# Members transposed by matmuls in column tiles of 32, and a changed split of rows

## Chip, core and metric

One kernel on one core of a Trainium2 chip. The metric is the device time of one execution in microseconds. TensorE (PE in the profile) multiplies matrices, VectorE (DVE) and GpSimd (POOL) multiply element by element, ScalarE (ACT) copies and applies functions, SyncE (SP) issues transfers.

## What is computed

512 groups of 48 persons each. Every pair of persons of a group (1128 pairs) gives an element-wise product of two rows of 256 numbers; a small network weighs each pair, and the products are pooled:

```python
v = person_embed[group]                       # 512 x 48 x 256
iu, ju = np.triu_indices(G, k=1)              # 1128 pairs
e = v[:, iu, :] * v[:, ju, :]
h = sigmoid(einsum('bpd,dh->bph', e, W1) + b1)        # 30 hidden
a = sigmoid(einsum('bph,ho->bpo', h, W2) + b2)[..., 0]
a_hat = softmax(a, axis=1)
second = einsum('bpd,bp,d->b', e, a_hat, p)
return sigmoid(first + second) * 2.0 - 1.0
```

All numbers are fp32. `first` is a sum of one gathered number per person.

## The kernel before

Four groups make a *quad*; 128 quads are worked through in order, and 8 quads make a *block* (BLOCK). Two quads (8 groups, 384 persons) share three gathered tiles of 128 persons each: `gathered`, two slots of three tiles. GpSimd issues the gathers (L312).

For each quad:

- TensorE transposes the members (`transpose_quad`, L537): for each half of the 256 numbers one piece of 128 persons and one of 64, four transposes with the identity over the whole array. The result `members` (PSUM, two slots) has the numbers on the partitions and 192 persons in a row. It is done two quads ahead.
- ScalarE copies it to `ringed` in SBUF (L688, L689).
- The pairs of a group are laid out as a ring: 42 of the 48 members (RN) give 20 rows of 42 products and a half row. VectorE does the first rows of a quad (L463 the first 11, L466 the half row, L469 the rest up to `rows_dve(quad)`), GpSimd does the others (L343). ROWS_DVE, indexed by the quad's place in its block, says how many VectorE takes; ROWS_DVE_LAST does so for the last four quads. A row is 336 elements on each partition.
- TensorE multiplies the products by the weights, in column tiles: the array is used as four tiles of 32 columns, one per group of the quad (`make_scores`, L551, two halves of 431 pairs). The other 6 members (XH) are not multiplied pair by pair: ScalarE scales the weights by them (`scale_weights`, L698, a block ahead), and TensorE multiplies the ring by these (`make_member_scores`, L563, column tiles too). `make_gates` (L575) is the second layer for the quad before, again in column tiles.
- In some quads TensorE also transposes a piece of the next heads (`transpose_heads`, L544): four pieces a block, two of 128 and two of 64 persons.
- ScalarE takes tanh of the scores (L738) and of by_member (L740); SyncE stores them (L282), and every fourth quad's gates in 12 pieces (L295).

The order on TensorE within a quad is written out by hand: first half of the scores (waits for VectorE's first rows), gates of the quad before, members of quad + 2 (waits for VectorE's last rows, and the gather), second half of the scores (waits for GpSimd's rows), by_member, heads. `pairs` and `score` have two slots, so VectorE and GpSimd start on a quad when the scores of two quads before are done and its `ringed` is there. Near the end SyncE loads the stored rows back (L265, L279), and the last sums are made.

A matmul on fp32 shows in the trace as two MATMUL records with a weight load (PEld) each; a transpose shows as one.

Of the kernel before, what the change touches and what calls it, by code (L numbers as in the profile page):

```python
# [3 lines left out]


def group_scores_program(nc, r_group, table, p, w1, b1, w2, b2, sum_rows, gate_rows, out):

# [20 lines left out]
    P = 128  # L30

    B, G = r_group.shape
# [14 lines left out]
    QB = 4  # L47
    QUADS = B // QB
    CT = P // QB
# [23 lines left out]
    OWN = 2  # L73
    FIRST_SCALINGS = (SCALINGS // 2, SCALINGS * 3 // 4, SCALINGS)
    ROWS_FIRST = -(-BANK // RN)
    ROWS_DVE = (15, 15, 15, 16, 15, 15, 15, 15)
    ROWS_DVE_LAST = (15, 14, 14, 13)
    GATE_STRIDE = CT // QB
    GATE_ROWS = max(SEGS, STEP)
# [10 lines left out]
    assert GATE_ROWS <= GATE_STRIDE and REST * PACK == P and BLOCKS % PACK == 0 and P == QB * BG and 2 * FG * PAIRS + MEMBER + 2 * BANK <= CH * HEAD_ROWS * CT  # L90
    assert ROWS_FIRST < min(ROWS_DVE + ROWS_DVE_LAST) and max(ROWS_DVE) < ROWS and FETCH_EARLY < QUADS - STEP

    def rows_dve(quad):
        return ROWS_DVE[quad % BLOCK] if quad < QUADS - STEP else ROWS_DVE_LAST[quad % STEP]

# [16 lines left out]
    with ExitStack() as ctx:  # L112
        def sb(name, shape, dt=F32):
            return ctx.enter_context(nc.sbuf_tensor(name, shape, dt))

        def psum(name, shape):
            return ctx.enter_context(nc.psum_tensor(name, shape, F32))
# [4 lines left out]
        ident = sb("ident", [P, P])  # L122
# [27 lines left out]
        gathered = sb("gathered", [P, 2, GT, D + 2])  # L150
        heads_rows = sb("heads_rows", [P, 2, 2, D + 2])
# [18 lines left out]
        members = psum("members", [P, 2, 512])  # L170
        score = psum("score", [P, 2, 2, 512])
        by_member = psum("by_member", [P, 512])
# [57 lines left out]
        with nc.Block() as block:  # L230
# [292 lines left out]
            def _(pe):  # L523
                pe.wait_ge(s_ident, 1)

                def transpose_quad(quad):
                    o = quad // 2
                    slot = o % 2
                    if quad % 2 == 0:
                        pe.wait_ge(s_gath_even[slot], 16 * (GT - 1) * (o // 2 + 1))  # L530
                        parts = ((0, 0, P, 0), (1, 0, HALF_TILE, P))
                    else:
                        pe.wait_ge(s_gath_odd[slot], 16 * (o // 2 + 1))
                        parts = ((2, 0, P, HALF_TILE), (1, HALF_TILE, P, 0))
                    for c in range(CH):
                        for j, p0, p1, col in parts:
                            last = nc.tensor.transpose(members[:, quad % 2, c * QB * G + col:c * QB * G + col + p1 - p0],  # L537
                                                       gathered[p0:p1, slot, j, c * P:(c + 1) * P], ident[p0:p1, p0:p1])
                    last.then_inc(s_members, 1)

                def transpose_heads(block, c, j, col):
                    rows = HEAD_TILES[j][1] - HEAD_TILES[j][0]
                    r0, slot = (REST * (block % PACK), block // PACK % 2) if j else (0, block % 2)
                    return nc.tensor.transpose(by_member[:, col:col + rows],  # L544
                                               heads_rows[r0:r0 + rows, slot, j, c * P:(c + 1) * P],
                                               ident[r0:r0 + rows, r0:r0 + rows])

                def make_scores(quad, s):
                    for c in range(CH):
                        for t in range(QB):  # L550
                            last = nc.tensor.matmul(score[CT * t:CT * (t + 1), quad % 2, s, 0:BANK], weights[:, c, :],  # L551
                                                    pairs[:, quad % 2, c, t, s * BANK:(s + 1) * BANK],
                                                    start=(c == 0), stop=(c == CH - 1))
                    return last
# [42 lines left out]
                for k, rows in enumerate((rows_of_persons, rows_neg)):  # L597
                    for h in range(2):
                        last = nc.tensor.transpose(members[:, 1, (2 * k + h) * IH:(2 * k + h + 1) * IH], rows[:, h, :],
                                                   ident[0:IH, 0:IH])  # L600
                last.then_inc(s_rowsT, 1)
                transpose_quad(0)
                pe.wait_ge(s_gath_heads[0], 16)
                pe.wait_ge(s_gath_rest[0], 16)
                for c, j in HEAD_PIECES:
                    last = transpose_heads(0, c, j, c * HEAD_ROWS + HEAD_TILES[j][0])
# [6 lines left out]
                for quad in range(QUADS):  # L613
                    block, at = divmod(quad, BLOCK)
# [3 lines left out]
                    last = make_scores(quad, 0)  # L618
# [20 lines left out]
                    last = make_member_scores(quad)  # L639
                    if heads_with(quad):  # L640
                        later, c, j = heads_with(quad)
# [3 lines left out]
                        last = transpose_heads(later, c, j, MEMBER)  # L645
# [4 lines left out]
                for j in range(GT):  # L650
                    last = nc.tensor.matmul(members[:, 1, 0:2 * STEPS], group_of[:, j, :], firsts[:, j:TILE_ROWS:GT],
                                            start=(j == 0), stop=(j == GT - 1))
                last.then_inc(s_by_oct, 1)
                for s in range(SEGS):
# [9 lines left out]
                                 stop=True).then_inc(s_totalT, 1)  # L664
# [135 lines left out]
```

## Time and profile before

| | us |
|---|---|
| three runs before, median | 778.89 |
| lowest, highest | 776.59, 779.79 |
| the profiled execution | 778.72 |
| its span, first to last instruction | 777.0 |
| PE busy | 748.9 (96%) |
| DVE busy | 747.8 (96%) |
| ACT busy | 683.9 (88%) |
| POOL busy | 673.0 (87%) |

The time holds a little more than the span. Busy shares are averages over a start, blocks that look alike, and a tail. On the chain that ended last, 47% of the span are scores (L551), 17% by_member, 14% members and 8% gates of TensorE.

### The profile page before, as it was taken

How to read it: one execution, taken by the hardware profiler on the slowest of the kernel's cores; microseconds unless marked ns; L12 is line 12 of the kernel's file. 1: busy time of each engine (PE TensorE's matmuls, PEld its weight loads, DVE VectorE, ACT ScalarE, POOL GpSimd, SP SyncE). 2: the span in 40 equal slices, each digit the busy share in tenths (PEclk: the TensorE clock that was granted, in tenths of full speed). 3: DMA queues.
4: the chain of work that ended last, by engine and by line, in shares of the span. 5: the costliest groups of instructions: out<-in, count | busy, mean ns of one | idle time of the engine just before them, and what ended most of it. 6: DMA issues, size and time to landing. Idle time of an engine off the chain costs nothing.

```text
span 777.0 us, 43869 instructions
## 1 busy us (share of the span) xinstructions
PE 748.9 (96%) x19976; PEld 428.5 (55%) x19976; DVE 747.8 (96%) x441; ACT 683.9 (88%) x1675; POOL 673.0 (87%) x362
## 2 busy tenths in 40 slices
PE   4899999999999999999999999999999999999997
PEld 1454555555555555555556555555555555555553
DVE  6998999999999999999999999999999999999997
ACT  3999999898989899999999999899998999999644
POOL 7988898988888888998889898898888989889875
PEclk9999999999999999999999999999999999999998
DMA  4232323323232322423223332332223223232622
GB/s 54 49 49 39 54 45 50 51 43 48 45 59 42 50 46 39 62 46 47 47 43 54 48 52 48 47 50 45 49 44 54 48 43 53 41 50 48 181 61 60
DMA packets 25593, 40.55 MB, mean 52 GB/s; under 512 B 16764, under 2 KB 17008, under 8 KB 25408
## 3 DMA queue, kind: packets, MB, share of 16 engines
q0 software_dynamic: 10368, 28.55, 24.7%
q1 hardware_dynamic: 13592, 9.19, 4.3%
q8 instruction: 157, 2.57, 1.4%
q14 instruction: 28, 0.23, 0.1%
q10 hardware_dynamic: 1448, 0.01, 0.1%
HBM read 33.17 MB, written 4.48 MB: 48 GB/s over the span
## 4 chain that ended last, share of the span: by engine, by line
PE 87%; ACT 8%; DMA 2%; issue 2%; SPq 1%; POOL 0%; DVE 0%; DVEq 0%; ACTq 0%
PE score L551 47%; PE by_member L563 17%; PE members L537 14%; PE gates_of L575 8%; ACT scaled L698 5%; PE by_member L544 2%; ACT hidden L738 1%; DMA scaled<-sum_rows 1%; SPq L295 1%; DMA heads_rows<-in_table_dram,heads_idx 1%; ACT hidden L740 0%; ACT ringed L688 0%; DMA raw_soon<-in_r_group_dram 0%; POOL gathered L312 0%; DMA gate_rows<-gates 0%
## 5 line engine op out<-in xcount | busy, mean ns | idle before, releaser
L463 DVE TENSOR_TENSOR pairs<-members,ringed 128x3696 f32<-128x3696 f32 x128 | 512.3, 4002 | 17.6 <-ACT ringed L689 8.1
L343 POOL TENSOR_TENSOR pairs<-ringed 128x1680 f32<-128x1680 f32 (+2 forms) x128 | 453.8, 3546 | 46.7 <-PE score L551 36.1
L551 PE MATMUL score<-pairs,weights 128*32 128x431 f32 x4096 | 428.8, 533 | 1.4 <-issue 1.2
L698 ACT ACTIVATE scaled<-heads,weights 128x192 f32<-128x192 f32 (+1 forms) x992 | 418.4, 617 | 0.0
L312 POOL DMA_INDIRECT gathered<-in_table_dram,person_idx x186 | 180.5, 970 | 37.8 <-issue 30.9
L469 DVE TENSOR_TENSOR pairs<-members,ringed 128x1344 f32<-128x1344 f32 (+2 forms) x128 | 202.1, 1579 | 0.0
L563 PEld LDWEIGHTS by_member<-ringed,scaled 128*32 128x32 f32 x12288 | 158.4, 110 | 73.7 <-issue 62.7
L551 PEld LDWEIGHTS score<-pairs,weights 128*32 128x32 f32 x4096 | 114.8, 109 | 133.1 <-issue 117.7
L563 PE MATMUL by_member<-ringed,scaled 128*32 128x47 f32 (+4 forms) x12288 | 164.8, 205 | 6.5 <-ACT scaled L698 3.1
L738 ACT ACTIVATE hidden<-score,bias 128x862 f32<-128x862 f32 x127 | 125.5, 988 | 32.6 <-PE score L551 27.7
L537 PE MATMUL members<-ident,gathered 128*128 128x128 f32 (+1 forms) x512 | 128.4, 302 | 5.7 <-DMA gathered<-in_table_dram,soon_idx 3.8
L575 PEld LDWEIGHTS gates_of<-hidden,gate_w 128*32 128x32 f32 x2976 | 77.7, 109 | 53.9 <-issue 46.6
L537 PEld LDWEIGHTS members<-ident,gathered 128*128 128x128 f32 (+1 forms) x512 | 70.5, 138 | 66.1 <-issue 7.4
L575 PE MATMUL gates_of<-hidden,gate_w 128*32 128x94 f32 x2976 | 87.4, 244 | 0.5 <-issue 0.5
L740 ACT ACTIVATE hidden<-by_member,bias 128x267 f32<-128x267 f32 x127 | 61.7, 486 | 27.6 <-PE by_member L563 13.8
L688 ACT COPY ringed<-members 128x384 f32<-128x384 f32 x128 | 66.3, 518 | 8.8 <-PE members L537 8.8
L466 DVE TENSOR_TENSOR pairs<-members,ringed 128x168 f32<-128x168 f32 x128 | 41.2, 322 | 0.0
L689 ACT COPY ringed<-members 128x160 f32<-128x160 f32 x128 | 37.7, 295 | 0.0
L544 PE MATMUL by_member<-ident,heads_rows 128*128 128x128 f32 x64 | 19.4, 307 | 1.9 <-DMA heads_rows<-in_table_dram,heads_idx 1.9
L683 ACT COPY firsts_table<-gathered 128x6 f32<-128x6 f32 x64 | 14.6, 229 | 6.2 <-PE members L537 6.2
L326 POOL DMA_INDIRECT heads_rows<-in_table_dram,heads_idx x16 | 15.6, 978 | 4.9 <-issue 4.3
L750 ACT ACTIVATE gates<-gates_of,bias 128x376 f32<-128x376 f32 x31 | 17.9, 577 | 0.0
(88 smaller groups left out, 88.6 us busy)
## 6 DMA issues: line engine op xcount, KB each, us to landing
gate_rows<-gates SPq DMA_DIRECT2D x372, 5.9 KB
gathered<-in_table_dram,person_idx POOLq DMA_INDIRECT x186, 3.8
sum_rows<-hidden SPq DMA_DIRECT2D x124, 17.6 KB
scaled<-gate_rows SPq DMA_DIRECT2D x1, 1692.0 KB, 9.4
scaled<-sum_rows SPq DMA_DIRECT2D x1, 1692.0 KB, 13.8
scaled<-gate_rows SPq DMA_DIRECT2D x1, 493.5 KB, 4.2
scaled<-sum_rows SPq DMA_DIRECT2D x1, 493.5 KB, 6.1
heads_rows<-in_table_dram,heads_idx POOLq DMA_INDIRECT x24, 4.2
```

The lines of the kernel that those rows point to most:

```text
L312: nc.gpsimd.indirect_dma_start(gathered[:, o % 2, j, :], None, table[:, :], bass.IndirectOffsetOnAxis(ap=idx, axis=0)).then_inc(done[o % 2 ...
L343: nc.gpsimd.tensor_tensor(rows_of(quad, k0, ROWS + 1 - k0), repeated(ringed[:, quad % STEP, :, XH:G], ROWS + 1 - k0), ring_from(quad, k0, ...
L463: nc.vector.tensor_tensor(rows_of(quad, 1, ROWS_FIRST), repeated(here[:, :, XH:G], ROWS_FIRST), ring_from(quad, 1, ROWS_FIRST), ALU.mult). ...
L469: nc.vector.tensor_tensor(rows_of(quad, k0, nk), repeated(here[:, :, XH:G], nk), ring_from(quad, k0, nk), ALU.mult).then_inc(s_edve, 1)
L537: last = nc.tensor.transpose(members[:, quad % 2, c * QB * G + col:c * QB * G + col + p1 - p0], gathered[p0:p1, slot, j, c * P:(c + 1) * P ...
L551: last = nc.tensor.matmul(score[CT * t:CT * (t + 1), quad % 2, s, 0:BANK], weights[:, c, :], pairs[:, quad % 2, c, t, s * BANK:(s + 1) * B ...
L563: last = nc.tensor.matmul(by_member[CT * t:CT * (t + 1), col:col + G - 1 - a], scaled_w[:, block % 2, c, a * BG + QB * at + t, :], ringed[ ...
L575: nc.tensor.matmul(gates_of[CT * j:CT * (j + 1), at:at + QUARTER], gate_w[:, s, :], hidden[:, quad % 2, pair:pair + QUARTER], start=(s == ...
L688: nc.scalar.copy(ringed[:, quad % STEP, :, 0:G], here)
L698: last = nc.scalar.activation(to, by, ACT.Copy, scale=weights[:, c, h:h + 1])
L738: nc.scalar.activation(by_ring, score[:, slot, :, 0:BANK], ACT.Tanh, bias=bias1[:, :]).then_inc(s_read, 1)
L740: last = nc.scalar.activation(here[:, 0:MEMBER], by_member[:, 0:MEMBER], ACT.Tanh, bias=bias1[:, :])
```

## The change

The members and the heads are transposed by ordinary matmuls. The gathered rows are the weights, 32 columns of them at a time, each for its own column tile; the columns p0 to p1 of the identity are the moving operand, over all 128 partitions, and pick the persons. Each whole-array transpose becomes four matmuls. The helper writes `to[x:x+32]`, so the result lies where it lay. In ROWS_DVE quad 3 of a block goes from 16 to 15 rows for VectorE, and quad 4 from 15 to 14. GpSimd does what is left of the 20. The first transposes of the program, of the index rows, stay as they are.

```diff
-    ROWS_DVE = (15, 15, 15, 16, 15, 15, 15, 15)
+    ROWS_DVE = (15, 15, 15, 15, 14, 15, 15, 15)
...
+                def transpose(to, rows, p0, p1):
+
+                    for x in range(0, P, CT):
+                        last = nc.tensor.matmul(to[x:x + CT, :], rows[:, x:x + CT], ident[:, p0:p1], start=True, stop=True)
+                    return last
+
...
                     for c in range(CH):
                         for j, p0, p1, col in parts:
-                            last = nc.tensor.transpose(members[:, quad % 2, c * QB * G + col:c * QB * G + col + p1 - p0],
-                                                       gathered[p0:p1, slot, j, c * P:(c + 1) * P], ident[p0:p1, p0:p1])
+                            at = c * QB * G + col
+                            last = transpose(members[:, quad % 2, at:at + p1 - p0], gathered[:, slot, j, c * P:(c + 1) * P],
+                                             p0, p1)
                     last.then_inc(s_members, 1)
...
-                    return nc.tensor.transpose(by_member[:, col:col + rows],
-                                               heads_rows[r0:r0 + rows, slot, j, c * P:(c + 1) * P],
-                                               ident[r0:r0 + rows, r0:r0 + rows])
+                    return transpose(by_member[:, col:col + rows], heads_rows[:, slot, j, c * P:(c + 1) * P], r0, r0 + rows)
```

On TensorE, from the first half of quad 1's scores to the second, before the change (`x8`: so many matmuls in a row):

```order
L551 MATMUL score<-pairs,weights 32x431 x8
L575 MATMUL gates_of<-hidden,gate_w 32x94 x12
L537 MATMUL members<-ident,gathered 128x128
L537 MATMUL members<-ident,gathered 128x64
L537 MATMUL members<-ident,gathered 128x128
L537 MATMUL members<-ident,gathered 128x64
L551 MATMUL score<-pairs,weights 32x431 x8
```

and at the same place after it:

```order
L559 MATMUL score<-pairs,weights 32x431 x8
L583 MATMUL gates_of<-hidden,gate_w 32x94 x12
L532 MATMUL members<-ident,gathered 32x128 x4
L532 MATMUL members<-ident,gathered 32x64 x4
L532 MATMUL members<-ident,gathered 32x128 x4
L532 MATMUL members<-ident,gathered 32x64 x4
L559 MATMUL score<-pairs,weights 32x431 x8
```

The place is the same; four matmuls of 32 columns stand for each one of 128, and their neighbours have the same shape now.

On GpSimd, quads 2 to 5, before (the multiplications of quads 3 and 4 are the second and third; 210 is 5 rows of 42, 168 is 4):

```order
L343 TENSOR_TENSOR pairs<-ringed 128x8x210
L312 DMA gathered<-in_table_dram,person_idx 128x258
L326 DMA heads_rows<-in_table_dram,heads_idx 128x258
L343 TENSOR_TENSOR pairs<-ringed 128x8x168
L312 DMA gathered<-in_table_dram,person_idx 128x258 x2
L333 DMA heads_rows<-in_table_dram,heads_idx 128x258
L343 TENSOR_TENSOR pairs<-ringed 128x8x210
L312 DMA gathered<-in_table_dram,person_idx 128x258
L343 TENSOR_TENSOR pairs<-ringed 128x8x210
```

and after:

```order
L346 TENSOR_TENSOR pairs<-ringed 128x8x210
L315 DMA gathered<-in_table_dram,person_idx 128x258
L329 DMA heads_rows<-in_table_dram,heads_idx 128x258
L346 TENSOR_TENSOR pairs<-ringed 128x8x210
L315 DMA gathered<-in_table_dram,person_idx 128x258 x2
L336 DMA heads_rows<-in_table_dram,heads_idx 128x258
L346 TENSOR_TENSOR pairs<-ringed 128x8x252
L315 DMA gathered<-in_table_dram,person_idx 128x258
L346 TENSOR_TENSOR pairs<-ringed 128x8x210
```

Nothing moved past anything: the multiplications of quads 3 and 4 have one row more each (210 for 168, 252 for 210).

## Rows read from the trace of the kernel before

**Rows 1.** Busy time by engine in stretches of the span; PEclk is the granted clock

```profile
core 0: us, PE busy (x) PEld busy (x) DVE busy (x) ACT busy (x) POOL busy (x), PEclk, DMA share, GB/s
20.00:40.00 20.00, 17.01 (x354) 8.57 (x358) 18.49 (x10) 20.00 (x65) 17.94 (x12) 0.91 0.30 51
...
390.00:690.00 300.00, 298.70 (x8131) 172.18 (x8134) 295.47 (x157) 276.71 (x675) 266.68 (x139) 1.00 0.30 48
```

**Rows 2.** Timeline of TensorE, quads 64 to 72: start, us, engine, line, operation

```profile
400.23 0.68 PE L575 MATMUL gates_of<-hidden,gate_w 128*32 128x94 f32 x24
400.84 0.99 PE L537 MATMUL members<-ident,gathered 128*128 128x128 f32 x4
401.77 1.65 PE L551 MATMUL score<-pairs,weights 128*32 128x431 f32 x16
403.24 1.14 PE L563 MATMUL by_member<-ringed,scaled 128*32 128x47 f32 x96
404.22 1.65 PE L551 MATMUL score<-pairs,weights 128*32 128x431 f32 x16
405.66 0.70 PE L575 MATMUL gates_of<-hidden,gate_w 128*32 128x94 f32 x24
...
432.17 1.42 PE L563 MATMUL by_member<-ringed,scaled 128*32 128x47 f32 x96
433.52 0.27 PE L544 MATMUL by_member<-ident,heads_rows 64*128 64x64 f32 x1
...
447.38 0.99 PE L537 MATMUL members<-ident,gathered 128*128 128x128 f32 x4
```

**Rows 3.** Timeline of VectorE, quads 66 to 68

```profile
403.56 4.01 DVE L463 TENSOR_TENSOR pairs<-members,ringed 128x3696 f32<-128x3696 f32 x1
...
409.19 4.00 DVE L463 TENSOR_TENSOR pairs<-members,ringed 128x3696 f32<-128x3696 f32 x1
...
415.16 4.00 DVE L463 TENSOR_TENSOR pairs<-members,ringed 128x3696 f32<-128x3696 f32 x1
```

**Rows 4.** Timeline of GpSimd, quads 66 to 69 and 125

```profile
403.87 3.62 POOL L343 TENSOR_TENSOR pairs<-ringed 128x1680 f32<-128x1680 f32 x1
407.64 0.98 POOL L312 DMA_INDIRECT gathered<-in_table_dram,person_idx  x1 [0.16 <-issue]
...
409.90 2.86 POOL L343 TENSOR_TENSOR pairs<-ringed 128x1344 f32<-128x1344 f32 x1
...
415.46 0.95 POOL L333 DMA_INDIRECT heads_rows<-in_table_dram,heads_idx  x1 [0.30 <-issue]
416.43 3.62 POOL L343 TENSOR_TENSOR pairs<-ringed 128x1680 f32<-128x1680 f32 x1
...
421.21 3.62 POOL L343 TENSOR_TENSOR pairs<-ringed 128x1680 f32<-128x1680 f32 x1
...
746.06 4.34 POOL L343 TENSOR_TENSOR pairs<-ringed 128x2016 f32<-128x2016 f32 x1 [2.86 <-PE score L551]
```

**Rows 5.** Waits of GpSimd, 60 to 735 us: total, times, longest

```profile
POOL pairs L343 <- PE score L551: 29.4, 42, 1.1
...
POOL pairs L343 <- ACT ringed L689: 6.0, 7, 2.1
```

**Rows 6.** Timeline of GpSimd: multiplications of quads 16, 112 and 120

```profile
112.25 3.61 POOL L343 TENSOR_TENSOR pairs<-ringed 128x1680 f32<-128x1680 f32 x1
...
670.35 3.62 POOL L343 TENSOR_TENSOR pairs<-ringed 128x1680 f32<-128x1680 f32 x1
...
715.55 3.60 POOL L343 TENSOR_TENSOR pairs<-ringed 128x1680 f32<-128x1680 f32 x1
```

**Rows 7.** Timelines of TensorE and ScalarE in the tail, quads 120 to 122

```profile
724.28 1.65 PE L551 MATMUL score<-pairs,weights 128*32 128x431 f32 x16
...
736.18 0.53 PE L537 MATMUL members<-ident,gathered 128*128 128x128 f32 x2 [1.06 <-issue]
...
740.51 0.98 ACT L738 ACTIVATE hidden<-score,bias 128x862 f32<-128x862 f32 x1 [3.09 <-DMA sum_rows<-hidden]
```

**Rows 8.** Gathers on the page, part 6: times, us from issue to landing

```profile
gathered<-in_table_dram,person_idx POOLq DMA_INDIRECT x186, 3.8
```

**Rows 9.** Groups by line and form: by_member's weight loads

```profile
L563 PEld LDWEIGHTS by_member<-ringed,scaled 128*32 128x32 f32 x12288 | 158.4, 110 | 73.7 <-issue 62.7 <-ACT scaled L698 7.7
```

## The prediction

> **What bounds the kernel now.** Start with the busy time of the engines in stretches. In the middle of the kernel TensorE (PE), VectorE (DVE), ScalarE and GpSimd (POOL) are busy 298.7, 295.5, 276.7 and 266.7 of 300 us, at full granted clock [rows 1]. Four engines are that close, so shares decide nothing: each engine's cycle over one block of 8 quads has to be summed, and the longest sum binds. The stages of a quad on TensorE, start to start, come from its timeline [rows 2]: gates 0.61 (400.23 to 400.84), members 0.93, second half of the scores 1.47, by_member 0.98, first half of the scores 1.44. That makes 5.43 us, with no wait in it. The members of the block's first and of the next block's first quad start at 400.84 and 447.38, so a block takes 46.54 us. Of it 8 x 5.43 = 43.44 are those stages; the other 3.10 are four head pieces (an estimate: some 1.2, from the 0.27 that one is busy [rows 2]) and some quads whose by_member takes 1.35 in place of 0.98, with no releaser shown. TensorE is never idle: it binds.
>
> VectorE behind it: a quad of 15 rows takes 5.63 when nothing holds it (403.56 to 409.19), one of 16 rows 5.97 [rows 3]. A block of seven and one is 45.4 us. It loses the remaining 1.1 to waits.
>
> GpSimd next [rows 4]: start to start, a multiplication of 5 rows with one gather takes 4.78 (416.43 to 421.21), with two 6.03 (403.87 to 409.90), and each further gather 1.25 (0.95 and 0.30 before it). The odd quads have two gathers, the even ones one; quad 2 of a block has one more for the heads, quad 3 of every second block one more. With 4 rows in quad 3 it takes 6.53 with three gathers, so 5.28 with two. A block: quads 0, 4, 6 at 4.78, quads 1, 2, 5, 7 at 6.03, quad 3 at 5.28 or 6.53, in sum 43.7 or 45.0. GpSimd has slack, and the waits say the same: 29.4 us for scores and 6.0 for ringed between 60 and 735 us [rows 5]. Nearly all of that is TensorE being late.
>
> **The change, part by part.** *Gates and members on TensorE.* Before, gates (32 columns of the array) are followed by four transposes over the whole array, and those by scores in column tiles again. Now all of it is in column tiles. To price a stream of such matmuls I divide a stage by the columns that one column tile gets: by_member 0.98 us for 2 x 267 columns is 1.84 ns a column, the scores 1.47 for 2 x 431 are 1.71. Gates have 3 x 94 = 282 columns, which at those prices are 0.48 to 0.52; they take 0.61 where whole-array transposes follow. So about 0.1 us of that stage is the passage into the other shape [rows 2]. The Trainium skill (TensorEngine Tiling (Array Packing), Key Properties) says that changing the tiling mode, not just the tile, drains TensorE; this trace agrees with that by those 0.1 us. By that rule gates fall to 0.50; without it they would stay at 0.61 and the gain below would be 0.25 a quad and not 0.36, at the same time for the kernel, since another engine is then the longest either way.
>
> The members as matmuls: per quad 2 x (128 + 64) = 384 columns in each tile. At 1.71 and 1.84 ns they are 0.66 to 0.71; at the price of gates with everything in it (0.61 / 282 = 2.16 ns) 0.83. I take 0.68, since by_member has as short steps and also loads new weights for each. Gates I take at 0.50. The two together go from 1.54 to 1.18 (bounds 1.14 and 1.44): 0.36 less per quad. The four head pieces of a block have as many columns as one quad's members, so they save about one such 0.25 more. TensorE also gets more instructions: 156 matmuls in a quad before [rows 2] and 184 after, each with a weight load. If the long by_members come from feeding the queue, they grow with it, by some 0.3 a block. TensorE's block: 46.5 - 2.9 - 0.25 + 0.3 = 43.7 us; at the high end of the price 46.5 - 0.8 + 0.3 = 46.0.
>
> *Rows.* DVE's table goes from 16 to 15 rows in quad 3 and from 15 to 14 in quad 4. A row is 5.97 - 5.63 = 0.34 us there; DVE's block goes from 45.4 to 44.7. GpSimd gets two more rows a block, not one: 4 to 5 in quad 3 and 5 to 6 in quad 4. A row of it is 3.62 - 2.86 = 0.76 in the one pair of its rows and 4.34 - 3.62 = 0.72 in the other [rows 4]. Its block: quad 3 becomes 6.03 or 7.28, quad 4 5.50, in sum 4.78 x 2 + 5.50 + 6.03 x 4 + 6.03 or 7.28 = 45.2 or 46.5, mean 45.8.
>
> *ScalarE* keeps its work, 276.7 of 300 us, or 42.9 us in a block of 46.5.
>
> **So the bound moves.** TensorE 43.7, DVE 44.7, ScalarE 42.9, GpSimd 45.8: GpSimd becomes the longest, 0.7 under today's 46.5. But its start is not what ends the quad today. It ends the multiplication of quad 120 at 715.55 + 3.60 = 719.15, and the scores that need it start at 724.28 [rows 6, 7]: 5.1 us in which TensorE is behind. Once GpSimd binds, those scores start as it ends, and that slack is gained too. It takes some blocks in which GpSimd falls behind DVE by 45.8 - 44.7 = 1.1 each.
>
> GpSimd's chain: in the start ScalarE binds (busy 20.00 of 20 us in the stretch from 20 to 40 [rows 1]), and its work stays, so I leave the start as it is: GpSimd begins quad 16 at 112.25 [rows 6]. Then twelve blocks, six of 45.2 and six of 46.5: 550.2, so quad 112 starts at 662.4 (now 670.35). Block 14 has no gathers for heads: 45.2 - 1.25 = 43.95, but DVE's 44.7 is longer there; GpSimd is behind, so its own sum counts: quad 120 at 706.4, its end at 710.0, and the scores at 710.1 where they start at 724.28 now: 14.2 us less. Can its gathers feed it? They land 3.8 us after issue [rows 8]; the last of two is issued 5.05 after its multiplication starts (3.62 + 0.16 + 0.98 + 0.30), so it lands 2.8 after the next one starts, and the transposes (0.68) still fit before that one ends at 3.6. This is just enough and no more.
>
> *The tail* after those scores takes 777.0 - 724.28 = 52.7. It hangs on transfers: ScalarE waits 3.09 us for a store that stands behind the loads of earlier rows [rows 7]. They start as the scores of quad 120 are through, so they move with them. Inside the tail two stages of gates and members are on the path (0.7), and a stall of 1.06 without releaser before 736.18 loses its place. I take 51.9, with 51 to 54 as bounds, since more instructions to fetch beside those loads may cost as well.
>
> Sum: span 710.1 + 51.9 = 762.0. The profiled execution was 778.72 for a span of 777.0, so 1.7 more: **763.7 us**; it lies 0.2 under the median of 778.89.
>
> **Rivals.**
> (A) *The forecast*, 759 to 769: the low end if the tail takes 51 and the blocks before quad 16 give 3 us as well, the high end if the tail takes 54 and GpSimd still waits 3 us in all. For it: TensorE's margin under GpSimd is 2.1 us a block, so the price of members may be anything up to 0.94 without effect.
> (B) *GpSimd is longest but does not run free.* Four engines stand within 3 us a block, and the gathers land just in time. If a quarter to a third of today's 35.4 us of waits stays, it costs 9 to 12: 770 to 775. Against it: DVE has 1.1 us a block in hand and can run 5 us ahead.
> (C) *No gain.* Members at 0.95 to 1.05 bring TensorE's block to 45.9 to 46.7: 774 to 781. For it: transposes cost about that today (0.93), and nothing says yet that matmuls with gathered rows as weights are cheaper. Against it: it needs 2.6 ns a column, more than any row has.
> (D) *Slower.* What is transposed is now the weights. by_member's loads are 110 ns each [rows 9] and hide behind other tiles' matmuls. If loads of members are not drawn ahead, because each comes right behind a wait, eight rounds of a load (0.11) and a stream (about 0.09) make 1.6 in place of 0.68: a block of 43.7 + 7.4 = 51.1, 4.6 over today's, and over 15 blocks 69 us: about 848. It decides from 1.04 us for members (46.5). Against it: the same column tiles take 96 loads in 0.98 us in by_member. The Trainium skill (Perfetto Trace Analysis, Transposes) says to write logical transposes as transposes and not as standard matmuls, since they skip the arithmetic. Followed here, that rule gives a slower kernel; no row shows it, and the present transposes take 0.93 for 384 columns, which is dearer than the 1.84 ns a column of ordinary ones.
> (E) *The change is only a move of rows*, since transposes come out equal and TensorE stays the bound: that is (C) with its time.
>
> **Numbers.** A 0.62, B 0.18, C and E 0.11, D 0.06, and 0.03 for less than 759. About 0.5%, 3.9 us, is what a measurement tells from no change: faster means under 775.0. Faster 0.62 + 0.18 + 0.03 = 0.83, the same 0.11, slower 0.06. The range takes A and most of B: 759 to 773.
>
> **What would show it.** The profile after should show: members at 0.66 to 0.75 from their start to the next scores, and gates at 0.50; TensorE idle before second-half scores, released by pairs of GpSimd; GpSimd's waits for scores down from 29.4 to under 5; a period of about 45.8 per block; DVE now waiting for scores; quad 120's multiplication at about 706. It would be wrong if TensorE is still without idle time (C, D), or if GpSimd keeps waiting for ringed or scores (B), and the tail if its stalls without releaser grow beyond 2 us.

## The result, and the profile after

The changed kernel takes 807.34 us (805.53 to 811.13) where the kernel before takes 779.34: ratio 1.0373, 95% interval 1.0329 to 1.0418. It is slower by 3.7%. I had forecast 763.7, with 759 to 773 as range, and gave "slower" 0.06. Its profiled execution has a span of 803.5 us, at a mean granted clock of 0.993 (0.995 before).

First the same stretch as in [rows 1], busy time by engine in the middle of the changed kernel:

```profile
core 0: us, PE busy (x) PEld busy (x) DVE busy (x) ACT busy (x) POOL busy (x), PEclk, DMA share, GB/s
390.00:690.00 300.00, 280.84 (x9413) 195.72 (x9408) 282.34 (x151) 266.37 (x651) 267.70 (x136) 1.00 0.27 48
```

TensorE is busy 280.8 us where it was 298.7. VectorE fell from 295.5 to 282.3. Nobody is full now. The timeline of TensorE in the changed kernel, against [rows 2]:

```profile
398.93 0.50 PE L583 MATMUL gates_of<-hidden,gate_w 128*32 128x94 f32 x11
400.51 0.44 PE L583 MATMUL gates_of<-hidden,gate_w 128*32 128x94 f32 x11 [1.08 <-issue]
...
402.82 0.97 PE L571 MATMUL by_member<-ringed,scaled 128*32 128x47 f32 x66
404.07 0.47 PE L571 MATMUL by_member<-ringed,scaled 128*32 128x43 f32 x28 [0.28 <-issue]
...
411.19 0.38 PE L583 MATMUL gates_of<-hidden,gate_w 128*32 128x94 f32 x8
411.94 0.54 PE L583 MATMUL gates_of<-hidden,gate_w 128*32 128x94 f32 x16 [0.37 <-issue]
...
417.28 0.68 PE L583 MATMUL gates_of<-hidden,gate_w 128*32 128x94 f32 x24
417.77 0.85 PE L532 MATMUL members<-ident,gathered 128*32 128x128 f32 x32
418.43 1.64 PE L559 MATMUL score<-pairs,weights 128*32 128x431 f32 x16
```

Two things are to be seen. The last three rows give the stages: gates 0.49 us (417.28 to 417.77), members 0.66 (to 418.43). Over quads 10 to 117 of this trace the medians are the same, 0.49 and 0.66. These are the two prices that I had worked out, 0.50 and 0.68. The rows above show what I had not: in the middle of a stage, between two matmuls that wait for nothing, TensorE stands still for 0.3 to 1.1 us, and the releaser is "issue", which means none that the profile shows. I call such a wait a stall.

The sum of these waits, between 60 and 735 us: matmuls of TensorE that waited without releaser (total, times, longest), in the kernel before

```profile
PE by_member L563 <- issue: 1.8, 5, 0.4
PE members L537 <- issue: 0.8, 1, 0.8
PE gates_of L575 <- issue: 0.5, 2, 0.3
```

and in the changed one:

```profile
PE by_member L571 <- issue: 19.9, 42, 1.0
PE members L532 <- issue: 9.2, 19, 1.2
PE gates_of L583 <- issue: 9.1, 12, 1.1
PE score L559 <- issue: 2.6, 7, 0.8
```

3.1 us have become 40.8. GpSimd still waits, as the same view of the changed kernel says, and TensorE hardly ever waits for it (last row), so it never became the bound:

```profile
POOL pairs L346 <- ACT ringed L697: 22.1, 26, 2.2
...
POOL pairs L346 <- PE score L559: 12.8, 17, 1.4
...
PE score L559 <- POOL pairs L346: 0.4, 1, 0.4
```

Where do the stalls stand? Here are rows of TensorE's weight loads in the changed kernel, around three stalls:

```profile
398.93 0.28 PEld L583 LDWEIGHTS gates_of<-hidden,gate_w 128*32 128x32 f32 x7
400.51 0.23 PEld L583 LDWEIGHTS gates_of<-hidden,gate_w 128*32 128x32 f32 x11 [1.29 <-issue]
...
404.08 0.34 PEld L571 LDWEIGHTS by_member<-ringed,scaled 128*32 128x32 f32 x27 [0.41 <-issue]
...
424.52 0.14 PEld L583 LDWEIGHTS gates_of<-hidden,gate_w 128*32 128x32 f32 x2 [1.14 <-issue]
```

And the stretches from one stall to the next, with the number of weight loads in each (the x behind PEld):

```profile
399.30:403.70 4.40, 3.32 (x134) 2.77 (x128) 3.54 (x4) 3.53 (x10) 3.37 (x4) 1.00 0.25 52
403.70:411.50 7.80, 7.52 (x264) 5.01 (x253) 7.42 (x4) 7.18 (x20) 6.30 (x3) 1.00 0.17 35
411.50:423.40 11.90, 11.38 (x385) 7.36 (x382) 11.90 (x7) 10.72 (x27) 10.94 (x7) 1.00 0.36 52
```

Every load has a matmul, so 128, 253 and 382 loads are 256, 506 and 764 instructions; with the few semaphore waits between them that is one, two and three times 256. Counted over the whole trace (weight loads, matmuls and semaphore waits of TensorE in the order of their starts), 72 of the 80 stalls between 60 and 735 us, with 39.2 of the 40.8 us, stand at instruction 193 or 194 after a multiple of 256, in by_member, members, gates and scores alike. I call such a place a border. Not every border has a stall, and in the kernel before only 3 of the 8 stalls stand at one. The row of the instruction queue, from part 3 of the pages (packets, MB, share of the transfer engines), tells what comes in pieces of 256. Before:

```profile
q8 instruction: 157, 2.57, 1.4%
```

After:

```profile
q8 instruction: 188, 3.08, 1.5%
```

TensorE has 2 x 24,008 matmul and load records in the changed kernel and 2 x 19,976 in the one before: 255 and 254 for each packet. A packet is 256 instructions of TensorE, in 16,384 bytes. So the first reading was: TensorE runs out of instructions at the border of a packet. It has 368 a quad now and had 312.

The times of the packets in the same trace bear this out. Each of the 72 stalls ends 1.19 to 1.60 us after a packet of this queue has ended. Between two borders the queue starts exactly one packet there: the next never starts before a border is passed. A packet takes 0.97 us (median), and from its end to the start of the next it is never under 2.29 us, so two starts are never closer than 3.25 us. The changed kernel has one every 3.97 us (median), the kernel before one every 4.62.

Where did the 26.5 us of span come from? Here are GpSimd's multiplications of quads 16, 112 and 120, the counterpart of [rows 6]:

```profile
114.08 3.61 POOL L346 TENSOR_TENSOR pairs<-ringed 128x1680 f32<-128x1680 f32 x1 [0.49 <-PE score L559]
...
690.45 3.62 POOL L346 TENSOR_TENSOR pairs<-ringed 128x1680 f32<-128x1680 f32 x1 [0.59 <-PE score L559]
...
737.96 3.62 POOL L346 TENSOR_TENSOR pairs<-ringed 128x1680 f32<-128x1680 f32 x1 [0.75 <-PE score L559]
```

The start is 1.8 later, a block of 8 quads takes (690.45 - 114.08) / 12 = 48.03 us where it took 46.51 (18.3 in twelve blocks), block 14 costs 2.3 more, and the tail 803.5 - 737.96 = 65.5 where it was 61.5. In the tail the stalls are the longest, while the stored rows are loaded back. The first row is the second half of quad 120's scores, which began at 747.56; both stalls stand at borders:

```profile
747.60 1.94 PE L559 MATMUL score<-pairs,weights 128*32 128x431 f32 x15
...
758.49 0.86 PE L571 MATMUL by_member<-ringed,scaled 128*32 128x44 f32 x35 [2.86 <-issue]
...
773.82 0.39 PE L571 MATMUL by_member<-ringed,scaled 128*32 128x43 f32 x20 [1.76 <-issue]
```

### The profile page after: what moved, and what is told of

It reads as the page before. It is cut to its first block, busy times and chain, and to the rows that moved or that the text cites. A ratio compares the mean times of both kernels' runs of the same rounds, so it can differ in the third digit from the quotient of the medians.

```text
span 803.5 us, 51933 instructions
## 1 busy us (share of the span) xinstructions
PE 728.7 (91%) x24008; PEld 497.3 (62%) x24008; DVE 739.2 (92%) x441; ACT 683.5 (85%) x1675; POOL 695.9 (87%) x362
## 4 chain that ended last, share of the span: by engine, by line
PE 82%; issue 7%; ACT 7%; DMA 2%; SPq 1%; POOL 1%; DVE 0%; DVEq 0%; ACTq 0%; POOLq 0%
PE score L559 43%; PE by_member L571 19%; PE members L532 11%; PE gates_of L583 8%; ACT scaled L706 5%; PE by_member L532 2%; ACT hidden L746 1%; DMA scaled<-sum_rows 1%; SPq L298 1%; DMA heads_rows<-in_table_dram,heads_idx 1%; POOL pairs L346 0%; ACT hidden L748 0%; ACT ringed L696 0%; DMA raw_soon<-in_r_group_dram 0%; POOL gathered L315 0%
## 5 line engine op out<-in xcount | busy, mean ns | idle before, releaser
L346 POOL TENSOR_TENSOR pairs<-ringed 128x1680 f32<-128x1680 f32 (+1 forms) x128 | 476.9, 3726 | 50.3 <-PE score L559 24.3
L559 PE MATMUL score<-pairs,weights 128*32 128x431 f32 x4096 | 452.0, 531 | 5.3 <-issue 3.8
L571 PEld LDWEIGHTS by_member<-ringed,scaled 128*32 128x32 f32 x12288 | 180.4, 110 | 87.4 <-issue 65.2
L559 PEld LDWEIGHTS score<-pairs,weights 128*32 128x32 f32 x4096 | 155.1, 110 | 112.6 <-issue 100.2
L571 PE MATMUL by_member<-ringed,scaled 128*32 128x45 f32 (+4 forms) x12288 | 189.1, 206 | 29.5 <-issue 25.2
L472 DVE TENSOR_TENSOR pairs<-members,ringed 128x1344 f32<-128x1344 f32 (+1 forms) x128 | 191.5, 1496 | 0.0
L532 PE MATMUL members<-ident,gathered 128*32 128x128 f32 (+1 forms) x4096 | 127.7, 249 | 14.7 <-issue 10.5
L532 PEld LDWEIGHTS members<-ident,gathered 128*32 128x32 f32 x4096 | 109.8, 111 | 22.7 <-issue 20.4
L583 PE MATMUL gates_of<-hidden,gate_w 128*32 128x94 f32 x2976 | 99.7, 246 | 12.2 <-issue 10.0
L532 PE MATMUL by_member<-ident,heads_rows 128*32 128x64 f32 (+1 forms) x512 | 24.2, 260 | 1.4 <-DMA heads_rows<-in_table_dram,heads_idx 1.4
```

What stands on the lines that cost most here:

```text
L346: nc.gpsimd.tensor_tensor(rows_of(quad, k0, ROWS + 1 - k0), repeated(ringed[:, quad % STEP, :, XH:G], ROWS + 1 - k0), ring_from(quad, k0, ...
L472: nc.vector.tensor_tensor(rows_of(quad, k0, nk), repeated(here[:, :, XH:G], nk), ring_from(quad, k0, nk), ALU.mult).then_inc(s_edve, 1)
L532: last = nc.tensor.matmul(to[x:x + CT, :], rows[:, x:x + CT], ident[:, p0:p1], start=True, stop=True)
L571: last = nc.tensor.matmul(by_member[CT * t:CT * (t + 1), col:col + G - 1 - a], scaled_w[:, block % 2, c, a * BG + QB * at + t, :], ringed[ ...
L583: nc.tensor.matmul(gates_of[CT * j:CT * (j + 1), at:at + QUARTER], gate_w[:, s, :], hidden[:, quad % 2, pair:pair + QUARTER], start=(s == ...
```

## The experiments

All ratios are against runs of the kernel before on the same chip. "Stalls" is the sum of TensorE's matmul waits without releaser from 60 to 735 us, as in the rows above. Instructions a quad are TensorE's matmul records and weight loads, without the heads (which add little). ROWS_DVE is the new one in the change, rows_only, no_gathers, spread and tiles_few_gates_rows, 15 everywhere in few_gates_15, and the old one in the others.

| kernel | transposes | instr. a quad | packets | stalls us | time us | ratio (95%) |
|---|---|---|---|---|---|---|
| before | whole array | 312 | 157 | 3.1 | 778 to 781 | 1 |
| the change | tiles of 32 | 368 | 188 | 40.8 | 807.3 | 1.037 (1.033 to 1.042) |
| rows_only | whole array | 312 | 157 | 4.0 | 785.7 | 1.009 (1.006 to 1.011) |
| tiles_only | tiles of 32 | 368 | 188 | 56.2 | 816.8 | 1.048 (1.040 to 1.055) |
| whole_matmul | whole array, matmul | 320 | 161 | 0.3 | 796.1 | 1.021 (1.017 to 1.026) |
| tiles64 | tiles of 64 | 336 | 170 | 8.9 | 789.5 | 1.015 (1.010 to 1.020) |
| short_added | whole array | 376 | 188 | 15.7 | 831.7 | 1.068 (1.063 to 1.074) |
| long_added | whole array | 328 | 164 | 1.2 | 814.5 | 1.048 (1.045 to 1.051) |
| before_few_gates | whole array | 276 | 139 | 3.9 | 793.4 | 1.021 (1.018 to 1.025) |
| tiles_few_gates | tiles of 32 | 332 | 171 | 18.8 | 771.3 | 0.991 (0.988 to 0.994) |
| few_gates_again | tiles of 32 | 332 | 171 | 15.9 | 774.6 | 0.992 (0.990 to 0.994) |
| few_gates_short | tiles of 32 | 396 | 202 | 48.2 | 856.7 | 1.099 (1.096 to 1.102) |
| few_gates_long | tiles of 32 | 348 | 178 | 8.7 | 798.6 | 1.023 (1.021 to 1.026) |
| no_gathers | tiles of 32 | 368 | 188 | 39.5 | 780.2 | 1.000 (0.997 to 1.003) |
| spread | tiles of 32 | 368 | 188 | 41.8 | 819.0 | 1.050 (1.047 to 1.052) |
| spread_few_gates | tiles of 32 | 332 | 171 | 11.0 | 790.2 | 1.013 (1.010 to 1.015) |
| tiles_few_gates_rows | tiles of 32 | 332 | 171 | 15.6 | 779.1 | 0.999 (0.997 to 1.001) |
| few_gates_15 | tiles of 32 | 332 | 171 | 18.2 | 778.6 | 0.997 (0.995 to 0.999) |

**rows_only** and **tiles_only** take the change apart.

```diff
-    ROWS_DVE = (15, 15, 15, 16, 15, 15, 15, 15)
+    ROWS_DVE = (15, 15, 15, 15, 14, 15, 15, 15)
```

> The kernel before with the new ROWS_DVE alone; transposes stay over the whole array. Theory F (the change lost its time because TensorE gets more instructions than its instruction fetch brings: 16 KB packets of 256, 157 before and 188 after, and stalls at every 256th instruction): instructions are as before, so no such stalls, 774 to 784 us. Theory R (the rows are the loss, GpSimd's two more a block stall the others): 795 or more.

> The changed kernel with the old ROWS_DVE. Theory F: the whole loss is here, 800 to 812 us, with TensorE's idle time without releaser as in the changed kernel. Theory R: 765 to 780.

rows_only has 785.7 us, 0.9% slower and 1.7 over what I expected; tiles_only has 816.8 (5 over). The transposes carry the loss. The split of rows costs 0.9% on the kernel before. With the transposes in tiles the new split has the lower ratio (1.037 against 1.048), but the two intervals touch, so a gain from it isn't shown.

**whole_matmul**: is it ordinary matmuls as such? (Old ROWS_DVE.)

```diff
-                    for x in range(0, P, CT):
-                        last = nc.tensor.matmul(to[x:x + CT, :], rows[:, x:x + CT], ident[:, p0:p1], start=True, stop=True)
-                    return last
+                    return nc.tensor.matmul(to[:, :], rows[:, :], ident[:, p0:p1], start=True, stop=True)
```

> Old ROWS_DVE; each transpose is one ordinary matmul over the whole array (128 weight columns), so members and heads have 2 matmul records and 2 weight loads for one before: 328 instructions of TensorE a quad, where before has 312 and the change 368. Theory F: near the kernel before in stalls; the stage itself is four passes of 192 columns twice (0.64 us) plus passages and loads, 0.9 to 1.2 us, so 778 to 795 us. Theory M (ordinary matmuls as transposes are what stalls, by their loads of gathered rows): 800 or more, with idle time next to members.

(The 328 in it should be 320: members have 8 instructions before and 16 here.) 796.1 us, one over the range for the count of instructions and under 800, and no stalls (0.3 us). Its members take 1.04 us in place of 0.93, and the passages between shapes stay:

```profile
402.28 0.67 PE L581 MATMUL gates_of<-hidden,gate_w 128*32 128x94 f32 x24
402.88 1.10 PE L531 MATMUL members<-ident,gathered 128*128 128x128 f32 x8
403.92 1.65 PE L557 MATMUL score<-pairs,weights 128*32 128x431 f32 x16
```

Ordinary matmuls with gathered rows as weights don't stall by themselves, here with 128 columns of weights at a time.

**short_added** and **long_added**: is it the number of instructions? Both add matmuls to the kernel before, whose results nobody uses, ahead of the members. They were meant to cost TensorE about the same time, in 64 and in 16 instructions.

```diff
+                        for k in range(4):
+                            for t in range(QB):
+                                nc.tensor.matmul(members[CT * t:CT * (t + 1), quad % 2, 508:512], weights[:, k % CH, :],
+                                                 ident[:, 0:4], start=True, stop=True)
                         transpose_quad(quad + 2)
```

```diff
+                        for t in range(QB):
+                            nc.tensor.matmul(members[CT * t:CT * (t + 1), quad % 2, 292:512], weights[:, 0, :],
+                                             pairs[:, quad % 2, 0, t, 0:220], start=True, stop=True)
                         transpose_quad(quad + 2)
```

> The kernel before with 16 matmuls of 4 columns, in column tiles, before the members of each quad (into unused columns of members, result not used): 64 instructions more a quad, 376 in all, and about 0.2 to 0.35 us of work. Theory F: stalls as in the changed kernel on top of the work, 820 to 850 us, TensorE's idle time without releaser at least 50 us, at every 256th instruction. Theory M or R: only the work, 0.2 to 0.35 x 126, so 800 to 822 us, with no growth of idle time.

> The kernel before with 4 matmuls of 220 columns in column tiles at the place of short_added's 16 of 4 columns, result not used: about the same time on TensorE (0.37 us a quad; the 16 took 0.38), but 16 instructions more a quad and not 64. short_added gave 831.7. Theory F: work alone, 0.38 less the 0.12 that gates lose, 0.26 x 126 = 33 us, and no stalls: 805 to 816 us. Theory W (it is only the work, not the number of instructions): the same as short_added, 826 to 836.

831.7 and 814.5 us: both within what the count of instructions says, though 17 us between them for 48 instructions is not much, and the stalls of short_added (15.7) are under the 50 I had expected. The 17 us understate it: from the start of the gates to the second half of the scores, a quad takes 1.92 us (median) in long_added and 1.82 in short_added, so the long ones are 0.10 us more work and the faster kernel. The stalls look like those of the change, and 15.1 of the 15.7 us stand at borders; in short_added:

```profile
402.96 0.39 PE L634 MATMUL members<-ident,weights 128*32 128x4 f32 x26
404.06 0.24 PE L634 MATMUL members<-ident,weights 128*32 128x4 f32 x6 [0.71 <-issue]
```

**tiles64**: fewer and larger tiles.

```diff
-                    for x in range(0, P, CT):
+                    for x in range(0, P, 2 * CT):
```

(and the slices of 2 * CT with it; old ROWS_DVE)

> Old ROWS_DVE; transposes by matmuls in two column tiles of 64: 336 instructions a quad where the change has 368 and whole_matmul 328. The stage in theory 1.0 us at most (two streams in parallel, four passes: 0.64 and passages). Theory F: stalls between those of whole_matmul and of tiles_only: 785 to 800 us. Theory M (column tiling as such stalls): 805 or more.

789.5 us, within the range from the count: 170 packets, stalls of 8.9, of which 4.8 at borders. A side reading: gates before members take 0.61 (403.79 to 404.40) as in [rows 2], since tiles of 64 beside tiles of 32 are another shape too:

```profile
403.79 0.68 PE L583 MATMUL gates_of<-hidden,gate_w 128*32 128x94 f32 x24
404.40 0.89 PE L532 MATMUL members<-ident,gathered 128*64 128x128 f32 x16
```

**tiles_few_gates** and **before_few_gates**: take instructions away elsewhere. The gates of a quad come from 3 matmuls of 376 columns in place of 12 of 94; each third of the pairs has its own column tile, and four quads accumulate in one place. The result's stores follow the new layout. It costs more columns (376 for 282 in a tile) and 36 instructions less. The transposes of tiles_few_gates are those of the change, its ROWS_DVE the old one.

```diff
-                    at = quad % STEP * QUARTER
                     for s in range(SEGS):
-                        for j in range(QB):
-                            pair = s * SEG + j * QUARTER
-                            nc.tensor.matmul(gates_of[CT * j:CT * (j + 1), at:at + QUARTER], gate_w[:, s, :],
-                                             hidden[:, quad % 2, pair:pair + QUARTER], start=(s == 0), stop=(s == SEGS - 1))
+                        nc.tensor.matmul(gates_of[CT * s:CT * (s + 1), 0:SEG], gate_w[:, q, :],
+                                         hidden[:, quad % 2, s * SEG:(s + 1) * SEG], start=(q == 0), stop=(q == STEP - 1))
...
-                                part = quad_rows[:, s * SEG:(s + 1) * SEG].rearrange("t (j w) -> j t w", w=QUARTER)
-                                sp.dma_start(part, gates[s:P:GATE_STRIDE, step % 2, qq * QUARTER:(qq + 1) * QUARTER]
+                                sp.dma_start(quad_rows[:, s * SEG:(s + 1) * SEG],
+                                             gates[CT * s + qq:CT * (s + 1):GATE_STRIDE, step % 2, :]
                                              ).then_inc(s_gateout[step % 2], 16)
```

> Transposes in column tiles of 32 as in the change, old ROWS_DVE, but gates by 3 matmuls of 376 columns (one column tile for each third of the pairs, accumulated over four quads, as the last quads do it) and not 12 of 94: 332 instructions a quad, gates 0.16 us longer. Theory F: the stalls at every 256th instruction nearly vanish and the gain of the transposes is seen: 765 to 782 us. Theory M: still 800 or more, since the transposes are the same.

> The kernel before with those 3 matmuls of gates: 276 instructions a quad, gates 0.16 us longer. Theory F: the long by_member stages (1.35 for 0.98 us, without releaser) become fewer, which gives back some 0.15 us a quad: 770 to 788 us. If they are not from instruction fetch: work alone, 0.16 x 126 = 20 us, so 795 to 802.

771.3 us for tiles_few_gates: 45 us under tiles_only, with more work on TensorE and the same transposes, and 0.9% under the kernel before. The stalls fell from 56.2 to 18.8. before_few_gates has 793.4, neither of its two ranges, 1.6 under the second. On a kernel with hardly any stalls the rearranged gates are a loss of 2%, most of it their own stage: 0.75 us a quad for 0.64, some 14 us of the 15. So the gain of the other is not the gates' own. And the long by_members stayed: from first to last matmul 1.09 us (mean) where the kernel before has 1.10. So on the whole they don't come from the number of instructions.

**few_gates_short** and **few_gates_long** repeat the pair of added matmuls there, where the kernel is near its limit; **few_gates_again** is the control.

> tiles_few_gates once more, as control of the three beside it and of its gain: 0.991 of the kernel before was measured, so 0.985 to 0.997, or 768 to 777 us.

> tiles_few_gates with 16 matmuls of 4 columns before the members (results unused): 396 instructions a quad, 0.38 us more work. Theory F (number of instructions): stalls above those of the changed kernel, 845 to 880 us. Theory W (work alone): 0.38 x 126 = 48 us, 805 to 822.

> The same with 4 matmuls of 220 columns: 348 instructions a quad, 0.37 us more work. Theory F: 800 to 822 us, some 35 us or more under few_gates_short. Theory W: as few_gates_short within 8 us.

856.7 and 798.6 us: with about the same work, 48 instructions a quad make 58 us of difference, where on the kernel before they made 17. Of the 58 us, 39.5 are in the counted stalls (48.2 against 8.7). few_gates_long is 1.4 under its range; "the work alone", by which the two should be within 8 us, is refuted. TensorE's waits without releaser in few_gates_short:

```profile
PE by_member L571 <- issue: 20.1, 34, 1.8
PE members L532 <- issue: 8.8, 17, 1.5
PE members L640 <- issue: 6.8, 12, 1.0
PE score L559 <- issue: 6.8, 13, 1.7
```

and in few_gates_long:

```profile
PE by_member L571 <- issue: 4.2, 11, 1.1
PE by_member L532 <- issue: 1.7, 3, 0.7
PE score L559 <- issue: 1.2, 4, 0.4
```

**no_gathers**: are the packets late because the gathers share the transfer engines?

```diff
-                    if o < OCTS:
+                    if o < 4:
                         (gather_even if quad % 2 else gather_odd)(o)
```

(the waits of TensorE for gathers are held at those of the first eight quads)

> The changed kernel without the gathers of members after the first 8 quads (the persons of those are used again, so this part of the work is left out): GpSimd has 1.5 us less a quad, and the transfer engines carry no gathers of members. Theory F: the stalls come from the way instructions are fetched and stay: 795 to 810 us. Theory C (the fetches are slow because gathers share the transfer engines): stalls at every 256th instruction fall to less than half, 765 to 785 us.

780.2 us (ratio 1.000, 0.997 to 1.003). Neither theory has the whole of it. The stalls stay as they were, 39.5 us for 40.8:

```profile
PE by_member L571 <- issue: 27.0, 42, 2.9
PE members L532 <- issue: 6.1, 14, 0.8
PE gates_of L583 <- issue: 4.3, 9, 0.9
PE score L559 <- issue: 2.1, 5, 0.8
```

So it isn't the gathers of members that make the packets late; the transfer queues carry 16.98 thousand packets here for 25.6. But 27 us went away with the stalls in place. GpSimd has less work, and it now waits long:

```profile
POOL pairs L346 <- ACT ringed L697: 148.4, 79, 3.3
...
POOL pairs L346 <- PE score L559: 73.5, 38, 2.9
```

It would be tempting to say that in the change a stall costs so much because GpSimd, started late by it, has no slack to catch up. The trace of the change speaks against it: GpSimd ends a quad's rows 5.9 us (median) before the scores that need them, and TensorE's matmuls wait 0.4 us for it between 60 and 735 us. What got shorter are stages of TensorE: by_member with the heads 1.49 us a quad for 1.59, members 0.75 for 0.80, gates 0.59 for 0.63. Why, no run here shows; GpSimd's gathers, its work and the transfers were not taken away separately.

**spread** and **spread_few_gates**: is it the density of short matmuls, or their number? (The helpers get the new arguments.)

```diff
-                    make_scores(quad, 1).then_inc(s_score, 1)
+                    make_scores(quad, 1, (0,))
...
-                    last = make_member_scores(quad)
+                    make_member_scores(quad, 0, XH // 2)
+                    make_scores(quad, 1, (1,)).then_inc(s_score, 1)
+                    last = make_member_scores(quad, XH // 2, XH)
```

> The changed kernel, all its instructions kept, but by_member's 48 short matmuls go in two halves: first 4 matmul groups of the scores' second half, by_member for 3 members, the other scores, by_member for 3 more. Theory F1 (TensorE uses instructions faster than they are fetched only where short matmuls stand together; one packet of 256 takes 3.3 us from packet to packet at least, by_member uses 192 in 1 us): more even use, fewer stalls, 785 to 800 us where the change has 807. Theory F2 (only the mean rate counts, 368 instructions a quad): 803 to 812, since the scores are also ready 0.5 us later.

> tiles_few_gates (332 instructions a quad, 771.3 us) with by_member in two halves as in spread. F1: 760 to 770 us, the rest of its stalls gone, GpSimd or VectorE the bound. F2: 769 to 776.

819.0 and 790.2 us, both above either of their ranges and worse than without. The stalls did not fall in spread (41.8 for 40.8). In spread_few_gates they did (11.0 for 18.8 and 15.9), and still it takes 16 to 19 us more: the sum of stalls is not the whole of the time. Spreading by half a by_member doesn't help, and the waits for scores grow: ScalarE's in spread are 74.5 us where the change has 20.2, VectorE's 48.6 where it has 16.8 (total, times, longest):

```profile
ACT hidden L748 <- PE score L559: 74.5, 85, 2.1
...
DVE pairs L466 <- PE score L559: 48.6, 65, 1.9
```

**tiles_few_gates_rows** and **few_gates_15**: other splits of rows on the faster version, the first with the split of the change, the second with 15 rows for VectorE in all quads (shown):

```diff
-    ROWS_DVE = (15, 15, 15, 16, 15, 15, 15, 15)
+    ROWS_DVE = (15, 15, 15, 15, 15, 15, 15, 15)
```

> tiles_few_gates with the new ROWS_DVE (15, 15, 15, 15, 14, 15, 15, 15). Theory P (the prediction's sums of rows: VectorE 45.4 and GpSimd 44.4 with the old, 44.7 and 45.8 with the new): 771 to 776, no gain, since the longest is as long. If VectorE is what binds and GpSimd has slack: 764 to 769.

> tiles_few_gates with ROWS_DVE 15 in all quads: VectorE's block 45.0 us, GpSimd's 45.1, where the old split has 45.4 and 44.4. If VectorE is what holds it, 766 to 770; if TensorE's stalls hold it and GpSimd's later end only adds, as tiles_few_gates_rows (ratio 0.999 against 0.991) says, 772 to 778.

779.1 us, ratio 0.999 (0.997 to 1.001), and 778.6 us, 0.997 (0.995 to 0.999), against 0.991 and 0.992 with the old split. Both are above their ranges, by 3 and by 0.6 us. One or two rows a block more on GpSimd cost, though by my sums of blocks the longest engine hardly changes, and the stalls don't grow (15.6 and 18.2). GpSimd's waits are not slack that it can give away; where the cost arises stays open.

## Why the prediction was wrong

- **Prices of stages**: right. Gates 0.49 and members 0.66 us, forecast 0.50 and 0.68. The passage between shapes (0.1 us on the gates) went away as forecast, and came back in tiles64. The rule of the Trainium skill (TensorEngine Tiling (Array Packing), Key Properties) that a change of tiling mode drains TensorE fits both.
- **TensorE's block: the step that failed.** I wrote that TensorE gets 184 matmuls for 156 in a quad, and that feeding the queue might cost "some 0.3 a block". That term was mis-sized. The waits without releaser alone grew by 37.7 us between 60 and 735 us, in some 14.5 blocks of 46.5 us: 2.6 a block. A block takes 48.03 us, and TensorE's 43.7 never came to be. The other terms of the sum were good. If one takes each stage's mean only over those of quads 10 to 117 in which it has no counted wait, they are 1.47 and 1.46 for the halves of the scores, 0.52 for gates, 0.68 for members, 1.34 for by_member with the heads, in sum 5.47 a quad or some 43.7 a block. What lies between that and 48.03 is more than the counted stalls; the rest may be shorter halts in the same stages, which this view doesn't count, but it was not taken apart.
- **Where the 0.3 came from.** I had taken it from by_members of 1.35 us without a releaser [rows 2] and scaled them with the number of instructions, by a fifth. The traces show another thing in them. In the kernel before they stand in fixed quads of a block (1, 4, 5 and at times 2 and 3), and by_member is about as long with a border in it (1.11 us from first to last matmul) as without (1.07); before_few_gates keeps them. In the changed kernel it is 1.56 with a border and 1.21 without. The real mark was the stall of 1.06 in the tail [rows 7]: it stands at a border and ends 1.35 us after a packet. I took it for something that would lose its place, a gain.
- **Scaling by number is wrong too.** The stalls grow much faster than the instructions: a fifth more made 3.1 us into 40.8, and 36 less bring tiles_only from 56.2 to 18.8.
- **GpSimd becomes the bound**: it didn't, since TensorE got no faster. It waits 34.9 us, 35.4 before [rows 5].
- **The slack of 5.1 us before the scores of quad 120** was not gained, for the same reason: it is 6.0 now (741.58 to 747.56).
- **Rows**: the cost of a row was right, the use was not. By my sums two rows more on GpSimd were free or better; rows_only and tiles_few_gates_rows show 0.8 to 0.9% of loss. My reading, not shown: sums of an engine's block are a lower bound, and four engines that wait for each other within a quad lose more.
- **The tail**: from the scores of quad 120 it takes 55.9 us (747.56 to 803.5), forecast 51.9 with 51 to 54 as bounds, with a stall of 2.86. I had named stalls over 2 us as what would show this part wrong.
- **Rivals**: the slower one, D, had the right sign and the wrong mechanism. Loads of gathered rows are 111 ns and hide like others; whole_matmul has no stalls. Slower was due to the number of instructions, not to loads. The rule of the Trainium skill (Perfetto Trace Analysis, Transposes), to write transposes as transposes, gave the right advice for this kernel as it stands. The arithmetic that it speaks of was not what cost: the matmuls' stage is shorter by 0.27 us than the transposes'.

What is shown: the transposes' part carries the loss; nearly all stalls of the change stand at borders of 256 instructions and end 1.2 to 1.6 us after a packet of instructions has ended; at about equal work their sum grows with the number of instructions; fewer instructions elsewhere turn the same transposes into a gain of 0.8 to 0.9%. What stays open: when the next packet is asked for, and so where the limit lies. The number in a quad alone doesn't tell it: the change has 368 and 40.8 us of stalls, short_added 376 and 15.7. Open are also the time in halts too short to be counted, why one row more on GpSimd costs as much as it does, and what no_gathers gained.

## What to carry to other kernels

Count TensorE's instructions as a resource of its own: in this kernel a packet of 256 comes every 4 to 5 us, and waits without releaser at distances of 256 instructions say that it is late. Test the distance before using such waits in a sum: here the long by_members, which have no releaser either, were of another kind. Before splitting one matmul into four short ones, look whether such waits are there already, and save instructions somewhere else first (longer matmuls of more columns, as for the gates). Where several engines are within 5% of each other, the longest engine's sum is a floor and not a forecast.

## What was not expected of the hardware

- The share of the transfer engines doesn't show the limit: the instruction queue takes 1.2 to 1.7% of them in all kernels here, and without gathers the stalls are the same (39.5 us for 40.8).
- In the changed kernel a packet of instructions never starts before the border ahead of it is passed, and the 72 stalls at borders end 1.19 to 1.60 us after a packet's end.
- The loss is steep: on the kernel before, 48 short instructions a quad cost 17 us over the same work (312 + 16 to 312 + 64), in the version with tiles 58 us (348 to 396).
- A stage in column tiles of 64 beside tiles of 32 has the same passage of 0.1 us as one over the whole array.
